# An attention kernel: TensorE's side pieces moved from fourteen places among the score products to seven

## The chip, the cores and the metric

One core of one Trainium2 chip runs the whole program. The metric is the device time in microseconds (us). Before the change it was 638.06 us (median of three runs, 631.62 to 641.48).

## The reference, cut to what matters

Sixteen batches of 256 tokens with 128 features pass an attention block and then a feed-forward block with experts.

```
h = layernorm(x) * (1 + ca) + sa                 # per batch
q, k, v = h @ wq + bq, h @ wk + bk, h @ wv + bv  # 16 heads of 8 features
p = softmax(q @ k.T / sqrt(8))                   # 256 x 256 for each head
x = x + ga * ((p @ v) @ wo + bo)
x = x + gb * ffn(layernorm(x) * (1 + cb) + sb)   # dense branch, six experts, and a
                                                 # rotation by expm(gens[0..3])
```

## The kernel before, in words

Every engine runs its own written-out program; semaphores join them. The attention part is a software pipeline over batches: `iterations` calls `step(b, f, u)` on each engine, for b from -4 to 15, with b = 1 to 12 in a hardware loop. In the step of batch b, TensorE computes for head n, in this order: the scores of batch b+1 (`scores`, L813) of which only the row maximum is taken, and the transposed scores of batch b (`scores_t`, L819), which are exponentiated. Each has two PSUM banks, used in turn by even and odd n. VectorE takes the row maximum out of the first (L1233), ScalarE the exponential out of the second (L611). TensorE starts head n only when both have finished head n-2.

These two pairs of matmuls of one head are called S(n) below; they use half of the array's rows each. Between them stand side pieces, each placed behind S(n) by the dictionary `SLOT`:

- X: `x_turn` (L850) transposes the normalised input of batch b+3; ScalarE's `x_modulate` makes h from it.
- QK and V: `qk` (L862) and `v` (L870) multiply that h; ScalarE's `qk_bias` (L626) and `v_evac` (L635) take the products out of PSUM.
- T1 and T0: `max_turn1`, `max_turn0` (L750) transpose the row maxima of heads 8 to 15 of batch b and of heads 0 to 7 of batch b+1; ScalarE's `max_evac1` and `max_evac0` (L585) take them out, and SyncE sends them by DMA into the score operands (L369).
- PV0 to PV3: `pv0`, `pv1`, `pv2`, `pv3` (L723), the probabilities of four heads times v; ScalarE's `o_evac` (L580) takes two of them out.
- OT1, OT0: `o_turn1`, `o_turn0` (L731) transpose that output; VectorE's `normalise1`, `normalise0` divide by the row sums.
- OB and PR: `o_back` (L738) transposes back, ScalarE's `o_back_evac` copies (L589), `project` (L745) multiplies by wo, VectorE's `residual` adds it to x (L1120).
- SQT and SQ: `square_turn` (L756) and `square` (L762) are one of 16 matrix squarings for expm; VectorE's `square_take` (L1133) takes the result.

VectorE also computes the layer-norm statistics of batch b+4 (`stats`, behind its maximum 3). GpSimd's program has no slots. Its order in a step is: split the row maxima of heads 8 to 15 of batch b into two parts (`split_max(b, u, 1)`, L438 and L440); wait for `qk_ok` and split q and k of batch b+3 (`split_qk`, L342 and L344); normalise the input of batch b+4 (L485, L487, L489, L491); split the maxima of heads 0 to 7 of batch b+1 (`split_max(b + 1, ..., 0)`, L438 and L440 again); wait for `y_done` of the batch before, gate wo and add the gated bias to x (L524, L526).

SyncE's order in a step is: the two DMAs of T1's maxima; the gate's DMA; eight DMAs of the split q and k, once `split_ok` has come (L376); the two DMAs of T0's maxima (L369). `stack_in` and `max_in` tell TensorE that they have landed; it waits for T0's maxima at S(0) of the next step, for T1's at S(8).

The wait that TensorE has ahead of T1 and T0, and the gpsimd lines that it rests on:

```
def max_transposes(b, r, bank):
    pe.wait_ge(max_split, 2 * b + r + 1)
...
if 0 <= f + 3 < BATCH:
    b3 = b + 3
    need(pool, qk_ok, b3 + 1)
...
if 0 <= f + 1 < BATCH:
    split_max(b + 1, (u + 1) % BUFS, 0)
```

The feed-forward part (`ffn`) follows with its own slots, which nothing here touches. In the steps of batches 13 to 15 the pieces X, QK and V are absent and pieces that prepare the feed-forward part are put in.

Of the kernel before, what the change touches and what calls it, by code (L numbers as in the profile page):

```python
# [39 lines left out]
TAYLOR = 10  # L40
# [20 lines left out]

SLOT = dict(

    x_turn=0, qk=2, max_turn1=2, pv3=1, o_turn1=4, v=5, pv0=6, o_back=8, project=9, pv1=10, max_turn0=11,
    square_turn=12, o_turn0=13, pv2=15, square=15,

    x_modulate=0, o_evac1=1, max_evac1=2, qk_bias=3, v_evac=6, o_back_evac=8, o_evac0=11, max_evac0=11,
    square_turn_evac=13,

    square_take=1, stats=3, normalise1=5, residual=10, square_due=14, normalise0=15,  # L70
)

CHUNK = dict(
# [17 lines left out]
def need(eng, sem, value):  # L91

    if not isinstance(value, int) or value > 0:
        eng.wait_ge(sem, value)
# [7 lines left out]
def build(nc, a, out):  # L102
    with ExitStack() as ctx:
        def sb(name, shape, dt=F32):
            return ctx.enter_context(nc.sbuf_tensor(name, shape, dt))

        def ps(name, shape):
            return ctx.enter_context(nc.psum_tensor(name, shape, F32))

        def sem(name):  # L110
            return ctx.enter_context(nc.semaphore(name))
# [51 lines left out]
        stats = sb("stats", [P, TPB, 6])  # L163
# [6 lines left out]
        qk = sb("qk", [P, 2, SEQ])  # L170
# [67 lines left out]
        my = ps("my", [P, 512])  # L238
# [17 lines left out]
        series_ok, rot_turned_sq, rot_t_sq_ok, square_done, square_steps, rot_ok = (  # L256
            sem(n) for n in ("series_ok", "rot_turned_sq", "rot_t_sq_ok", "square_done", "square_steps", "rot_ok"))
# [5 lines left out]
        v_ok, bo_sum_ok = (  # L263
            sem(n) for n in ("v_ok", "bo_sum_ok"))

        scores_done, row_max_ok, max_high_ok, max_split, max_turned, max_row_ok = (
            sem(n) for n in ("scores_done", "row_max_ok", "max_high_ok", "max_split", "max_turned", "max_row_ok"))
# [3 lines left out]
        o_norm, o_back_done, ot_ok, gated_ok, y_done, residual_ok = (  # L271
            sem(n) for n in ("o_norm", "o_back_done", "ot_ok", "gated_ok", "y_done", "residual_ok"))
# [62 lines left out]
        def squared(b):  # L335

            return b + 1
# [357 lines left out]
        def _(pe):  # L695
# [16 lines left out]
            def pv(b, u, g):  # L712

                r, i = g // 2, g % 2
                if g == 0:
                    pe.wait_ge(v_ok, b + 1)
                if i == 0:

                    need(pe, oraw_ok, 2 * b - 1 + r)
                pe.wait_ge(exp_done, 16 * b + 4 * g + 4)  # L720
                for t in range(TPB):
                    for j in range(4):
                        last = pe.matmul(pv_bank[r][VW * j:VW * (j + 1), 0:SEQ], v_blocks[:, u, t, 8 * r + 2 * j + i, :],  # L723
                                         prob[:, (4 * g + j) % 8, SEQ * t:SEQ * (t + 1)],
                                         start=(i == 0 and t == 0), stop=(i == 1 and t == TPB - 1))
                last.then_inc(pv_done, 1)

            def o_transposes(b, r, bank):
                pe.wait_ge(oraw_ok, 2 * b + r + 1)
                for t in range(TPB):  # L730
                    last = pe.transpose(bank[:, P * t:P * (t + 1)], o_raw[:, r, P * t:P * (t + 1)], ident[:])  # L731
                last.then_inc(o_turned, 1)

            def o_back(b):

                pe.wait_ge(o_norm, 2 * b + 2)
                for t in range(TPB):
                    last = pe.transpose(my[:, P * t:P * (t + 1)], o_tok[:, t, :], ident[:])  # L738
                last.then_inc(o_back_done, 1)

            def project(b, par):
                pe.wait_ge(ot_ok, b + 1)
                pe.wait_ge(gated_ok, b + 1)
                for t in range(TPB):
                    last = pe.matmul(mx[:, EMB * t:EMB * (t + 1)], o_t[:, P * t:P * (t + 1)], wo_gated[:, par], start=True, stop=True)  # L745
                last.then_inc(y_done, 1)

            def max_transposes(b, r, bank):
                pe.wait_ge(max_split, 2 * b + r + 1)
                pe.transpose(bank[0:2 * 8 * TPB, 0:P], max_parts[:, r].bitcast(F32).rearrange("p a h -> p (a h)"), ident[:]).then_inc(max_turned, 1)  # L750

            def square_turn(m, bank=pv_bank[0]):

                need(pe, rot_ok, m - 1)
                for g in range(NG):
                    last = pe.transpose(bank[:, P * g:P * (g + 1)], rot[:, g, :], ident[:])  # L756
                last.then_inc(rot_turned_sq, 1)

            def square(m, bank=pv_bank[0]):
                pe.wait_ge(rot_t_sq_ok, m)  # L760
                for g in range(NG):
                    last = pe.matmul(bank[:, P * g:P * (g + 1)], rot_t[:, g, :], rot[:, g, :], start=True, stop=True)  # L762
                last.then_inc(square_done, 1)
# [41 lines left out]
            def step(b, f, u):  # L805


                live, smax, pre, post = 0 <= f < BATCH, 0 <= f + 1 < BATCH, 0 <= f + 3 < BATCH, 0 <= f - 1 < BATCH
                b3, un, ul = b + 3, (u + 1) % BUFS, (u + 3) % BUFS
# [13 lines left out]
                for n in range(HEADS):  # L823
# [17 lines left out]
                    if n == SLOT["x_turn"] and pre:  # L841
# [7 lines left out]
                        for t in range(TPB):  # L849
                            last = pe.transpose(mx[:, P * t:P * (t + 1)], xhat[:, t, :], ident[:])  # L850
                        last.then_inc(x_turned, 1)
                    if n == SLOT["pv3"] and post:
                        pv(b - 1, ul, 3)
                    if n == SLOT["max_turn1"] and live:
                        need(pe, o_norm, 2 * b - 1)
                        if f == 0:
                            pe.wait_ge(max_row_ok, 1)
                        max_transposes(b, 1, my)
                    if n == SLOT["qk"] and pre:
                        pe.wait_ge(h_ok, b3 + 1)  # L860
                        for i, w in enumerate(w_qk[ul % 2]):
                            last = pe.matmul(mx[:, SEQ * i:SEQ * (i + 1)], w, h_t[:], start=True, stop=True)  # L862
                        last.then_inc(qk_done, 1)
# [14 lines left out]
                    if n == SLOT["pv0"] and live:  # L878
# [3 lines left out]

                            pe.wait_ge(rot_ok, squared(b - 1))
                        pv(b, u, 0)
                    if n == SLOT["o_back"] and post:
                        if pre:
                            pe.wait_ge(v_ok, b3 + 1)
                        else:
                            pe.wait_ge(max_row_ok, 2 * b + 2)
                        o_back(b - 1)  # L890
                    if n == SLOT["project"] and post:
                        project(b - 1, ul % 2)
                    if n == SLOT["pv1"] and live:
                        pv(b, u, 1)
                    if n == SLOT["max_turn0"] and smax:
                        if post:
                            pe.wait_ge(ot_ok, b)
                        else:
                            pe.wait_ge(v_ok, b3 + 1)
                        max_transposes(b + 1, 0, my)  # L900
                    if n == SLOT["o_turn0"] and live:
                        if smax:
                            pe.wait_ge(max_row_ok, 2 * b + 3)
                        else:
                            pe.wait_ge(ot_ok, b)
                        o_transposes(b, 0, my)
                    if n == SLOT["pv2"] and live:
                        if f == 0:
                            pe.wait_ge(series_ok, TAYLOR)
                        pv(b, u, 2)  # L910
                    if n == SLOT["square_turn"] and live and f < BATCH - 1:
                        if f == 0:
                            pe.wait_ge(series_ok, TAYLOR)
                        pe.wait_ge(oraw_ok, 2 * b + 1)
                        square_turn(squared(b))
                    if n == SLOT["square"] and live and f < BATCH - 1:
                        square(squared(b))
                    if (f, n) in SERIES_AT:
# [38 lines left out]
            def between():  # L957

                pe.wait_ge(gen_abs_ok, 1)
                pe.matmul(pv_bank[0][:], ones[:], gen_abs[:].rearrange("p g j -> p (g j)"), start=True, stop=True).then_inc(gen_sums_done, 1)  # L960

            iterations(pe, step, between)

            def m2(q, p, c):
# [467 lines left out]
```

## Time and profile before

| what | value |
|---|---|
| median of three runs | 638.06 us |
| the profiled execution | 627.5 us |
| its span | 625.6 us |
| TensorE busy | 539.1 us, 86% |
| VectorE busy | 452.3 us, 72% |
| ScalarE busy | 297.4 us, 48% |
| GpSimd busy | 210.8 us, 34% |
| chain that ended last | TensorE 64%, VectorE 19%, issue 7%, ScalarE 4% |
| mean granted TensorE clock | 0.953 of full speed |

The span is the time from the first to the last instruction of the profiled execution; 1.9 us lie around it. Busy shares are averages over a stage in which attention is computed and one in which the feed-forward part is. A matmul's end is modelled, so the start of the next instruction is the better clock. In a row of the timeline the bracket tells how long the engine stood idle before it and what ended that.

### The profile page before, as it was taken

What the parts mean: (1) busy time and instruction counts of PE and PEld (TensorE: products, weight loads), DVE (VectorE), ACT (ScalarE), POOL (GpSimd) and SP (SyncE); (2) the same over time, 40 slices, a digit from 0 to 9 for tenths busy, and PEclk for the clock granted to TensorE, in tenths of its full rate; (3) what the DMA queues carried; (4) which work ended last, traced back from release to release, by engine and by line L of the source; (5) the groups of instructions that cost most, each with busy time, mean ns of one, the idle gap of its engine ahead of it and who ended that gap; (6) DMA issues with size and microseconds to landing.
All of it is one profiled execution on the core that took longest, in us unless ns stands there. A gap on an engine that the chain in (4) does not pass through costs nothing.

```text
span 625.6 us, 13633 instructions
## 1 busy us (share of the span) xinstructions
PE 539.1 (86%) x4259; PEld 404.9 (65%) x4259; DVE 452.3 (72%) x1253; ACT 297.4 (48%) x583; POOL 210.8 (34%) x332
## 2 busy tenths in 40 slices
PE   2589898898988989888897998988899898888994
PEld 1367555555555555555554677878788787878983
DVE  6667776767676676667876647878777878787665
ACT  1214666656666666566663643334333333333331
POOL 7732433322333322333113004242424342424121
PEclk9969998989898899889997999999989999999798
DMA  8541222311222112221200100010101010101000
GB/s 244 180 114 42 62 78 80 78 42 49 69 78 77 44 44 68 78 77 48 66 12 2 37 1 0 2 43 2 42 2 42 0 42 0 42 0 42 1 18 17
DMA packets 31349, 30.65 MB, mean 49 GB/s; under 512 B 2967, under 2 KB 30148, under 8 KB 31188
## 3 DMA queue, kind: packets, MB, share of 16 engines
q1 hardware_dynamic: 31316, 30.23, 17.1%
q8 instruction: 18, 0.29, 0.2%
q14 instruction: 15, 0.12, 0.1%
HBM read 10.78 MB, written 2.14 MB: 21 GB/s over the span
## 4 chain that ended last, share of the span: by engine, by line
PE 64%; DVE 19%; issue 7%; ACT 4%; DMA 2%; POOL 2%; SPq 1%; ACTq 0%; DVEq 0%; POOLq 0%
PE smax L813 14%; PE pv L723 11%; PE st L977 9%; PE smax L994 8%; DVE v_blocks L1154 3%; DVE gen_t L1315 3%; DVE v_blocks L1308 3%; PE pv L762 3%; PE mx L862 2%; PE pv L773 2%; PE st L819 2%; PE mx L745 2%; ACT qk L626 2%; PE pv L756 1%; PE my L870 1%
## 5 line engine op out<-in xcount | busy, mean ns | idle before, releaser
L1233 DVE TENSOR_REDUCE row_max<-smax 128x2 f32<-128x512 f32 x256 | 173.0, 687 | 79.8 <-PE smax L813 75.7
L611 ACT ACTIVATE prob<-st 128x512 f32<-128x512 f32 x256 | 148.8, 598 | 117.2 <-PE st L819 116.1
L676 ACT ACTIVATE prob<-smax,vec_cols 128x512 f32<-128x512 f32 x128 | 88.0, 687 | 132.9 <-PE smax L994 132.9
L813 PE MATMUL smax<-stacks 60*128 60x256 f32 x512 | 124.5, 337 | 8.6 <-DVE row_max L1233 7.5
L819 PE MATMUL st<-stacks 62*128 62x256 f32 x512 | 123.8, 335 | 0.3 <-ACT prob L611 0.2
L994 PE MATMUL smax<-stacks 128*128 128x512 f32 x384 | 122.2, 427 | 0.0
L813 PEld LDWEIGHTS smax<-stacks 60*128 60x128 f32 x512 | 78.2, 197 | 61.3 <-DVE row_max L1233 30.4
L977 PEld LDWEIGHTS st<-ew_rot,prob 128*128 128x128 f32 x768 | 103.6, 197 | 8.6
L977 PE MATMUL st<-ew_rot,prob 128*128 128x128 f32 x768 | 104.2, 280 | 0.0
L819 PEld LDWEIGHTS st<-stacks 62*128 62x128 f32 x512 | 77.3, 195 | 2.4 <-ACT prob L611 1.3
L1308 DVE SCALAR_TENSOR_TENSOR v_blocks<-st,w_gate,v_blocks 128x128 f32<-128x128 f32 x192 | 54.0, 343 | 30.0 <-PE st L977 28.5
L723 PE MATMUL pv<-prob,v_blocks 128*32 128x256 f32 x1024 | 74.7, 413 | 0.0
L994 PEld LDWEIGHTS smax<-stacks 128*128 128x128 f32 x384 | 65.4, 196 | 6.4 <-issue 0.4
L438 POOL CAST max_parts<-row_max 128x16 fp32r<-128x16 f32 x32 | 6.3, 197 | 107.8 <-DVE row_max L1233 107.8
L723 PEld LDWEIGHTS pv<-prob,v_blocks 128*32 128x32 f32 x1024 | 28.0, 114 | 21.9 <-issue 4.1
L342 POOL CAST qk_parts<-qk 128x512 fp32r<-128x512 f32 x15 | 9.2, 610 | 85.1 <-ACT qk L626 84.5
L977 PEld LDWEIGHTS pv<-w_ffn,prob 128*128 128x128 f32 x256 | 33.5, 191 | 2.8
L977 PE MATMUL pv<-w_ffn,prob 128*128 128x128 f32 x256 | 33.7, 275 | 0.0
L445 POOL TENSOR_SCALAR ve<-mv 128x4 f32<-128x4 f32 x16 | 3.7, 228 | 81.6 <-DVE mv L1147 81.6
L461 POOL TENSOR_TENSOR h<-h,mod_b 128x512 f32<-128x512 f32 x8 | 10.2, 1279 | 61.0 <-DMA mod_b<-mod_dram 52.2
L1154 DVE TENSOR_SCALAR v_blocks<-h,mv,rs 128x128 f32<-128x128 f32 x32 | 28.9, 963 | 0.9 <-POOL rs L447 0.9
L862 PE MATMUL mx<-h_t,w_attn 128*128 128x256 f32 x64 | 19.6, 435 | 1.3 <-ACT h_t L616 1.3
(210 smaller groups left out, 739.8 us busy)
## 6 DMA issues: line engine op xcount, KB each, us to landing
stacks<-qk_parts SPq DMA_DIRECT2D x128, 128.0 KB, 2.4
mod_b<-mod_dram SPq DMA_DIRECT2D x16, 192.0 KB, 3.5
w_ffn<-in_w_ffn SPq DMA_DIRECT2D x1, 2051.0 KB, 16.4
gate_b<-mod_dram SPq DMA_DIRECT2D x16, 128.0 KB, 2.9
out<-prob SPq DMA_DIRECT2D x8, 256.0 KB, 2.5
stacks<-max_rows SPq DMA_DIRECT2D x64, 8.0 KB
w_attn<-in_w_attn SPq DMA_DIRECT2D x1, 768.0 KB, 6.2
x_keep<-in_x SPq DMA_DIRECT2D x1, 384.0 KB, 7.9
```

Of the source, the lines that this page charges most:

```text
L611: act.activation(prob[:, n % 8, :], st_bank[n % 2][:], ACT.Exp, scale=SCALE).then_inc(exp_done, 1)
L676: act.activation(hid[:, c % 4, :], smax_bank[c % 2][:], ACT.Gelu, bias=b1c[:, c:c + 1]).then_inc(gelu_ok, 1)
L723: last = pe.matmul(pv_bank[r][VW * j:VW * (j + 1), 0:SEQ], v_blocks[:, u, t, 8 * r + 2 * j + i, :], prob[:, (4 * g + j) % 8, SEQ * t:SEQ * ...
L762: last = pe.matmul(bank[:, P * g:P * (g + 1)], rot_t[:, g, :], rot[:, g, :], start=True, stop=True)
L813: return pe.matmul(smax_bank[n % 2][:, SEQ * t:SEQ * (t + 1)], q_stack[row:row + TERMS, un, m, P * t:P * (t + 1)], k_stack[row:row + TERMS ...
L819: return pe.matmul(st_bank[n % 2][:, SEQ * t:SEQ * (t + 1)], k_stack[row:row + TERMS + 2, u, m, P * t:P * (t + 1)], q_stack[row:row + TERM ...
L862: last = pe.matmul(mx[:, SEQ * i:SEQ * (i + 1)], w, h_t[:], start=True, stop=True)
L977: last = pe.matmul(bank[:, EMB * t:EMB * (t + 1)], hid[:, c % 4, P * t:P * (t + 1)], w, start=first and t == 0, stop=final, skip_group_che ...
L994: last = pe.matmul(smax_bank[c % 2][:], w1_parts[:, wi, P * c:P * (c + 1)], xn_parts[:, p, xi, :], start=i == 0, stop=i == 2)
L1154: last = dve.tensor_scalar(dst(t), src(t), mv2[:, k, t, 0:1], rs2[:, k, t:t + 1], ALU.subtract, ALU.mult)
L1233: dve.tensor_reduce(row_max[:, (u + 1) % 2, place(n, u + 1)[2], :], smax_bank[n % 2][:].rearrange("p (t k) -> p t k", t=TPB), AX_X, ALU.ma ...
L1308: last = dve.scalar_tensor_tensor(out=acc[:, p, t, :], in0=st_bank[e % 2][:, EMB * t:EMB * (t + 1)], scalar=w_gate[:, p, t, e:e + 1], in1= ...
```

## The change

It alters `SLOT` for TensorE, ScalarE and VectorE, the order of TensorE's pieces within a slot, and the semaphore waits that keep `my`'s users apart. GpSimd's and SyncE's programs are the same. In a step with all pieces TensorE's side pieces before stand behind S(0), S(1), S(2), S(4), S(5), S(6), S(8), S(9), S(10), S(11), S(12), S(13) and S(15), and now behind S(1), S(4), S(7), S(9), S(12), S(14) and S(15).

```diff
-    x_turn=0, qk=2, max_turn1=2, pv3=1, o_turn1=4, v=5, pv0=6, o_back=8, project=9, pv1=10, max_turn0=11,
-    square_turn=12, o_turn0=13, pv2=15, square=15,
-
-    x_modulate=0, o_evac1=1, max_evac1=2, qk_bias=3, v_evac=6, o_back_evac=8, o_evac0=11, max_evac0=11,
+    x_turn=1, max_turn1=1, pv3=1, qk=4, v=4, o_turn1=7, pv0=7, max_turn0=9, pv1=9, o_back=12, square_turn=12,
+    o_turn0=14, project=14, pv2=15, square=15,
+
+    x_modulate=1, max_evac1=2, o_evac1=3, qk_bias=5, v_evac=6, o_evac0=10, max_evac0=10, o_back_evac=12,
     square_turn_evac=13,
 
-    square_take=1, stats=3, normalise1=5, residual=10, square_due=14, normalise0=15,
+    square_take=1, stats=3, normalise1=8, square_due=14, residual=15, normalise0=15,
...
-                    if n == SLOT["o_back"] and post:
+                    if n == SLOT["max_turn0"] and smax:
                         if pre:
                             pe.wait_ge(v_ok, b3 + 1)
                         else:
                             pe.wait_ge(max_row_ok, 2 * b + 2)
-                        o_back(b - 1)
-                    if n == SLOT["project"] and post:
-                        project(b - 1, ul % 2)
+                        max_transposes(b + 1, 0, my)
                     if n == SLOT["pv1"] and live:
                         pv(b, u, 1)
...
+                    if n == SLOT["o_back"] and post:
+                        pe.wait_ge(max_row_ok, 2 * b + (3 if smax else 2))
+                        o_back(b - 1)
                     if n == SLOT["square_turn"] and live and f < BATCH - 1:
...
                         square_turn(squared(b))
+                    if n == SLOT["o_turn0"] and live:
+                        if post:
+                            pe.wait_ge(ot_ok, b)
+                        else:
+                            pe.wait_ge(max_row_ok, 2 * b + 3)
+                        o_transposes(b, 0, my)
+                    if n == SLOT["project"] and post:
+                        project(b - 1, ul % 2)
+                    if n == SLOT["pv2"] and live:
+                        if f == 0:
+                            pe.wait_ge(series_ok, TAYLOR)
+                        pv(b, u, 2)
```

In slot 1 the order is now X, T1, PV3, and in slot 9 T0, PV1.

## Rows read from the trace of the kernel before

**Rows 1.** Windows: stretch, length, then busy us of each engine, granted clock, DMA share, GB/s.

```profile
72.62:303.72 231.10, 209.41 (x1945) 129.54 (x1944) 161.24 (x336) 144.58 (x312) 71.72 (x144) 0.95 0.23 65
...
320.77:342.98 22.21, 16.78 (x153) 9.87 (x152) 15.49 (x40) 10.55 (x22) 5.71 (x10) 0.85 0.03 9
...
360.27:625.60 265.33, 230.29 (x1562) 208.82 (x1558) 200.74 (x723) 97.91 (x154) 87.90 (x82) 0.97 0.07 17
```

**Rows 2.** Windows, same columns: one loop step of each kind.

```profile
110.83:129.37 18.54, 16.60 (x163) 10.40 (x162) 13.42 (x28) 11.99 (x26) 5.94 (x12) 1.00 0.26 67
129.37:149.25 19.88, 18.12 (x165) 11.05 (x164) 13.50 (x28) 11.99 (x26) 5.99 (x12) 0.91 0.23 63
```

**Rows 3.** Timeline, TensorE: start us, us, engine, line, operation, count: S(6), PV0, S(7), OB.

```profile
117.96 0.38 PE L813 MATMUL smax<-stacks 60*128 60x256 f32 x1
...
118.39 1.07 PE L723 MATMUL pv<-prob,v_blocks 128*32 128x256 f32 x16
119.39 0.38 PE L813 MATMUL smax<-stacks 60*128 60x256 f32 x1
...
120.06 0.44 PE L738 MATMUL my<-ident,o_tok 128*128 128x128 f32 x2
```

**Rows 4.** Timeline, TensorE: X, T1, QK, OT1, V, PR, T0, SQT, SQ.

```profile
111.26 0.44 PE L850 MATMUL mx<-ident,xhat 128*128 128x128 f32 x2
...
113.49 0.29 PE L750 MATMUL my<-ident,max_parts 128*32 128x128 f32 x1
113.61 1.03 PE L862 MATMUL mx<-h_t,w_attn 128*128 128x256 f32 x4
...
116.52 0.44 PE L731 MATMUL mx<-ident,o_raw 128*128 128x128 f32 x2 [1.21 <-ACT qk L626]
...
117.32 0.71 PE L870 MATMUL my<-w_attn,h_t 128*128 128x128 f32 x4
...
121.38 0.71 PE L745 MATMUL mx<-wo_gated,o_t 128*128 128x128 f32 x4 [0.17 <-ACT o_t L589]
...
123.89 0.28 PE L750 MATMUL my<-ident,max_parts 128*32 128x128 f32 x1
...
124.95 0.66 PE L756 MATMUL pv<-ident,rot 128*128 128x128 f32 x4 [0.34 <-ACT o_raw L580]
...
128.28 1.16 PE L762 MATMUL pv<-rot,rot_t 128*128 128x128 f32 x8
```

**Rows 5.** Timeline, VectorE and ScalarE: maxima 7 to 9, exponentials 7 and 8, statistics.

```profile
115.72 0.48 DVE L1247 BATCH_NORM_STATS2 stats<-x_keep 128x6 f32 x2
...
119.93 1.98 DVE L1233 TENSOR_REDUCE row_max<-smax 128x2 f32<-128x512 f32 x3 [0.73 <-PE smax L813]
119.97 1.08 ACT L611 ACTIVATE prob<-st 128x512 f32<-128x512 f32 x2 [0.55 <-PE st L819]
```

**Rows 6.** Groups by line, loop steps: busy, mean ns, idle before and releaser.

```profile
L1133 DVE COPY_PREDICATED rot<-todo,pv 128x512 f32<-128x512 uint32 x12 | 8.7, 729 | 0.0
```

**Rows 7.** Timeline, ScalarE and GpSimd: from the bias on q and k to the split maxima.

```profile
115.63 0.83 ACT L626 ACTIVATE qk<-mx,vec_cols 128x256 f32<-128x256 f32 x2
...
116.66 0.61 POOL L342 CAST qk_parts<-qk 128x512 fp32r<-128x512 f32 x1 [6.04 <-ACT qk L626]
117.35 1.27 POOL L344 TENSOR_TENSOR qk_parts<-qk,qk_parts 128x512 fp32r<-128x512 f32 x1
...
121.05 0.20 POOL L438 CAST max_parts<-row_max 128x16 fp32r<-128x16 f32 x1
...
121.33 0.22 POOL L440 TENSOR_TENSOR max_parts<-row_max,max_parts 128x16 fp32r<-128x16 f32 x1
```

**Rows 8.** Timeline, SyncE's queue: split q and k, then T0's maxima.

```profile
118.64 5.11 SPq L376 DMA_DIRECT2D stacks<-qk_parts  x8
...
125.06 1.17 SPq L369 DMA_DIRECT2D stacks<-max_rows  x2
```

**Rows 9.** Timeline, TensorE, step of batch 14: behind its longest wait.

```profile
334.07 0.58 PE L813 MATMUL smax<-stacks 60*128 60x256 f32 x1 [3.86 <-DVE row_max L1233]
...
334.80 1.93 PE L723 MATMUL pv<-prob,v_blocks 128*32 128x256 f32 x16
```

More of the change, by code:

```diff
@@ L851, in step @@
                         last.then_inc(x_turned, 1)
-                    if n == SLOT["pv3"] and post:
-                        pv(b - 1, ul, 3)
                     if n == SLOT["max_turn1"] and live:
@@ L858, in step @@
                         max_transposes(b, 1, my)
+                    if n == SLOT["pv3"] and post:
+                        pv(b - 1, ul, 3)
                     if n == SLOT["qk"] and pre:
@@ L889, in step @@
                             pe.wait_ge(max_row_ok, 2 * b + 2)
-                        o_back(b - 1)
-                    if n == SLOT["project"] and post:
-                        project(b - 1, ul % 2)
+                        max_transposes(b + 1, 0, my)
                     if n == SLOT["pv1"] and live:
                         pv(b, u, 1)
[L895 to L910, printed above, removed]
+                    if n == SLOT["o_back"] and post:
+                        pe.wait_ge(max_row_ok, 2 * b + (3 if smax else 2))
+                        o_back(b - 1)
                     if n == SLOT["square_turn"] and live and f < BATCH - 1:
```

## The prediction

> **What bounds the kernel now.** I first cut the span into stages with the view of windows [rows 1]. The twelve full loop steps take 231.1 us, 19.26 each, and TensorE is busy 209.4 of them; VectorE has 161.2. The feed-forward stage, 265.3 us, is not touched. Then I cut the loop step by step. Five steps take 18.54 to 18.67 us at the full clock (2.4 GHz), seven take 19.53 to 19.97 with a mean granted clock of 0.91, that is with one stretch at 1.2 GHz (one of each kind in [rows 2]). The sum over twelve is 8.5 us more than twelve times 18.55, so a clock fall costs 1.2.
>
> Next, the timeline of TensorE in a full-clock step. A piece's cost is its row's time less 0.07, since a PV row says 1.07 and S(7) starts 1.00 behind it [rows 3]. An S alone between two pieces takes 0.43 (117.96 to 118.39), two in a row take 0.67 (119.39 to 120.06), so a second S costs 0.24 [rows 3]. **Going out and coming back therefore costs 0.19, about 0.2, on top of the work.** The pieces [rows 4]: X 0.37, T 0.21 (0.12 with QK right behind it), QK 0.96, V 0.64, OT and OB 0.37, PR 0.64, SQT 0.59, SQ 1.09, and PV 1.00. TensorE waits 1.21 us for the bias on q and k ahead of OT1, 0.34 for `o_raw` ahead of SQT, 0.17 ahead of PR [rows 4], and about 0.2 for a maximum. Pieces and waits make up the 18.5.
>
> Last, the engines that feed these pieces. A maximum starts 0.54 behind its S (119.39 to 119.93) and three take 1.98, so 0.66 each; S(n+2) can't start before that. An exponential starts 0.58 behind S and two take 1.08 [rows 5]. And GpSimd: its queue stands idle 6.04 us until the bias on q and k is done at 116.46 (115.63 + 0.83). Then it splits q and k, normalises the next input, and only then splits the maxima for T0, ending at 121.55 [rows 7]. **That is 5.1 us from `qk_ok` to the split maxima**, in a queue without a gap over 0.2. The maxima themselves (head 7 ends near 120.6, rows 5) are not what it waits for. Today T0 is issued at 123.89 [rows 4], 2.3 us later, so nobody sees it.
>
> **The change, part by part.** Merging. Thirteen places become seven in a full step (the seventh, behind S(15), was there): six fewer goings out, 6 x 0.19 = 1.15 us less of TensorE per step. The Trainium skill, TensorEngine Tiling (Array Packing), section Key Properties, has the rule that changing the tiling mode drains the engine. Counting modes (S on half the rows, PV and T with 32 columns, the rest full), a step has 28 changes before and 17 after; at half of 0.19 each the rule would give 1.05 instead of 1.15, and of the two I keep the rows.
>
> The waits that go. OT1 stands two S further behind the bias than before (bias in ScalarE's slot 5, OT1 behind S(7)), SQT two S behind `o_evac0`, so 1.21 shrinks to about 0.3 and 0.34 to zero; late next there is the exponential of head 5 plus the bias.
>
> The runs. Between the groups S now stand in pairs, and a pair meets the two banks: S(n+2) needs S(n) + 0.54 + 0.66 + 0.06. I wrote the step out from these rows (us from S(0), full clock). S(1) 0.34; X, T1, PV3 from 0.66, 1.5 long; S(2) 2.2, S(3) 2.5. VectorE has maxima 0, 1, then the squaring's copy of 0.73 [rows 6], and ends maximum 2 at 3.4; S(4) 3.45. QK and V 3.9 to 5.4; S(5) 5.4. The statistics (about 0.8 with their second half; rows 5 show the first) make maximum 4 end at 5.5 and maximum 5 at 6.6; S(6) 5.75, S(7) 6.65. Exponential 5 starts at 5.97 and the 0.83 of the bias half a us later: `qk_ok` at 7.3. OT1 7.36, PV0 7.7, S(8) 8.7, S(9) 9.05, and T0 is due at 9.4.
>
> **The wait that comes.** T0 needs the split maxima, and GpSimd's order is not changed. It gets q and k at 7.3 instead of 5.6 (before: 116.46 less 110.83) and hands over the maxima 5.1 later, at 12.4. T0 is due at 9.4, only OT1, PV0, S(8) and S(9), 2.1 us, behind `qk_ok`. **TensorE stands 3.0 us at T0 in every full step.** Behind T0 are PV1 and all later S; VectorE and ScalarE finish maximum and exponential 9 and then wait for S(10). Earlier work can't shorten this: the 5.1 and the 2.1 both start at `qk_ok`.
>
> The rest of the step: T0 and PV1 12.45 to 13.6; S(10), S(11) 13.95; maximum 10 holds S(12) to 14.9; OB and SQT end 16.15; S(13), S(14); OT0 and PR end 17.75 (ScalarE's copy of `o_t` comes just in time); S(15); PV2, SQ end at 20.3. A full-clock step so goes from 18.55 to 20.3, +1.75, and without the new wait it would be 17.3. Over twelve steps +21.0.
>
> The queues passed. SyncE's eight DMAs start with the second half of the split, 9.3, and take 5.1 [rows 8]; T0's maxima have left ScalarE near 15.2 and are sent at once, 1.2 us of issue and about as much to land, 17.6, against S(0) at 20.3. If T0 were on time they would be sent at 14.4 and land near 16.8 against 17.3: thin, but covered. The residual and PR, later by five slots, let GpSimd start gating at 17.8 for 1.2 us; its next split of maxima waits for maximum 15 (19.0) anyhow. X waits for the residual, some 3 us before it. These cost nothing; with the cover gone the DMA would cost S(0) up to 0.5 a step.
>
> The edges, estimates. Batch 0's step has six more matmul groups of the series in between: its T0 would wait about 2 us, and it saves about 1: +1. The step before it: +0.5. Batches 13 to 15 have no QK, GpSimd is free, so no such wait. Batch 14's 3.86 us [rows 9] ahead of S(10) gets T0 and PV1 in front of it: -2. Together -0.5.
>
> The clock. Today it falls behind the 1.21 wait in seven of twelve steps. A wait of 3.0 should bring it down in nearly all; behind the 3.86 one the PV took 1.93 instead of 1.07 [rows 9]. What follows T0 is a PV, S, OB, SQT. Bounds: no fall left, -8.5; a fall in each at 2.2 (two PV-like pieces slow), +18. I take ten or eleven falls at 1.0, so +2, as the rows nearest are the falls of today.
>
> Sum: +21.0 - 0.5 + 2 = +22.5. On the profiled execution, 627.5 us with 1.9 around the span, that is 650. The median of the runs is 10.6 above the profiled one, so I put it on the median: 660.6, told as **660**.
>
> **The rivals.** (A) The merged kernel gets what it is built for, faster: T0 doesn't wait. This would need GpSimd to hand over the maxima 2.1 us behind `qk_ok`, not 5.1. For it speaks only that the maxima are ready in time; against it, the queue's rows. The step would be 17.3, twelve times -1.25 = -15, no clock falls -8.5, edges -2: 638 - 25 = 613. Chance 0.06.
> (B) The wait comes but the clock doesn't fall behind it, since all else in the step is denser: -8.5 instead of +2, 650, or less if S goes faster than I wrote. It is within 2% at or below 650.8. For it: the longest other wait falls to 0.9. Against: rows 9. Chance 0.16.
> (C) The 3.0 us bring the low clock in every step, and for twice as long: +18 instead of +2, 676. Chance 0.13.
> (D) The pairs in the middle cost more: each of the five S that wait for a maximum by 0.3 more, 12 x 1.5 = +18 beside the wait, of which those ahead of `qk_ok` add in full: about 672. Chance 0.05. Forecast 0.60.
>
> **How the numbers follow.** About 2% of 638 is what a measurement here can tell from none. The forecast alone, with its clock term between the bounds, spans 650 to 670. 8 in 10 with B and C: 645 to 675. Faster 0.06 (A). Within 2%: B's 0.16 less its upper part, plus a bit of the forecast's lower edge, 0.15. Slower 0.79.
>
> **What would show it.** In the profile after: a row of T0 (L750, the second in a step) with about 3 us of idle released by GpSimd's `max_parts` L440, twelve times; the OT1 row's bracket at 0.1 to 0.5; full-clock steps of 20.3 and a PV right behind T0 at 1.9 in most; GpSimd's idle ahead of L342 longer by some 2 us, and none ahead of L438 for T0; two S in a row 0.67 where no maximum holds them. If T0 shows no wait, the prediction is wrong in its main step; if it does and the total is under 645, the clock or the merging is worth more than I gave it.

## The result: 7% slower, with the step as written out and the clock not

The changed kernel took 683.6 us (median of four runs, 675.1 to 686.4) against 635.3 us of the kernel before in the same comparison (631.6 to 641.5): ratio 1.074, 95% interval 1.058 to 1.089. The forecast was slower, 660, range 645 to 675. The sign and the wait came as written, the size was missed by more than the range allowed. The ratios here and below leave out executions over 1.5% above the fastest of their kernel, so they can differ from the ratio of two medians.

The head of the page after. TensorE is busy 560 us instead of 539 although it does the same work with fewer goings out; the clock line is what has changed most in the first half.

```profile
span 681.2 us, 13633 instructions
...
PE 560.2 (82%) x4259; PEld 429.8 (63%) x4259; DVE 450.5 (66%) x1253; ACT 294.0 (43%) x583; POOL 210.9 (31%) x332
...
PEclk9979958996797688679769879999998999979998
...
L750 PE MATMUL my<-ident,max_parts 128*32 128x128 f32 x32 | 10.0, 313 | 38.0 <-POOL max_parts L440 38.0
```

The last row is the group of T1 and T0 in the table of groups: 38.0 us idle in front of it, all ended by GpSimd's split maxima. Before, it had none.

The windows after (columns as in [rows 1]): the eleven loop steps from the X of batch 1's step to that of batch 12's, one step at the full clock, and the two steps behind it. The last three rows cut the first of these two at its parts: the wait at T0, T0 to PR, and what follows.

```profile
75.33:335.14 259.81, 207.64 (x1784) 138.00 (x1782) 145.33 (x309) 129.68 (x287) 65.47 (x132) 0.80 0.19 52
...
123.24:143.47 20.23, 15.38 (x164) 10.30 (x163) 13.55 (x27) 11.50 (x26) 5.77 (x12) 1.00 0.22 62
143.47:167.27 23.80, 19.14 (x163) 12.74 (x162) 13.43 (x29) 11.82 (x26) 6.13 (x13) 0.78 0.19 53
167.27:191.20 23.93, 19.11 (x164) 12.65 (x164) 13.14 (x28) 11.81 (x26) 5.96 (x12) 0.79 0.18 51
152.90:155.90 3.00, 0.03 (x2) 0.00 (x0) 1.57 (x4) 1.02 (x2) 2.53 (x7) 0.81 0.33 92
155.90:164.50 8.60, 8.19 (x49) 5.48 (x49) 3.50 (x7) 4.05 (x9) 0.00 (x0) 0.50 0.34 96
164.50:171.20 6.70, 6.08 (x68) 3.94 (x67) 4.65 (x10) 3.35 (x8) 1.56 (x4) 0.96 0.00 0
```

The same eleven steps took 212.55 us before, at a mean clock of 0.94:

```profile
73.06:285.61 212.55, 192.79 (x1784) 119.12 (x1782) 147.83 (x308) 132.59 (x286) 65.78 (x132) 0.94 0.23 63
```

So of the 55.6 us between the two spans 47.3 lie in these eleven steps. A full-clock step went from 18.54 [rows 2] to 20.23: 11 x 1.69 = 18.6. The rest is clock: 259.81 - 11 x 20.23 = 37.3 us after, 212.55 - 11 x 18.54 = 8.6 before, 28.7 more. (One of the eleven has the full clock, eight take 23.8 to 24.0, and the first two 25.7 and 22.9.) At a mean clock of 0.78 a step of 23.80 has 23.8 x 0.22 x 2 = 10.5 us at 1.2 GHz; a disturbed step before had 19.88 x 0.09 x 2 = 3.6 [rows 2]. The clock falls while TensorE stands at T0 (0.81 in those 3.0 us), is low through T0, PV1, OB, SQT, OT0 and PR (0.50), and back for PV2.

The wait itself, in the timeline (all engines) of the step of 167.27. It is the chain of [rows 7] 5.1 us long, begun later:

```profile
173.78 0.83 ACT L626 ACTIVATE qk<-mx,vec_cols 128x256 f32<-128x256 f32 x2
...
174.87 0.61 POOL L342 CAST qk_parts<-qk 128x512 fp32r<-128x512 f32 x1 [8.13 <-ACT qk L626]
175.11 1.07 PE L723 MATMUL pv<-prob,v_blocks 128*32 128x256 f32 x16
...
178.71 0.61 POOL L491 TENSOR_TENSOR xhat<-xhat,rstd 128x256 f32<-128x256 f32 x1
179.27 0.20 POOL L438 CAST max_parts<-row_max 128x16 fp32r<-128x16 f32 x1
179.55 0.22 POOL L440 TENSOR_TENSOR max_parts<-row_max,max_parts 128x16 fp32r<-128x16 f32 x1
179.82 0.39 PE L750 MATMUL my<-ident,max_parts 128*32 128x128 f32 x1 [2.98 <-POOL max_parts L440]
180.15 1.94 PE L723 MATMUL pv<-prob,v_blocks 128*32 128x256 f32 x16
```

The bias on q and k ends at 174.61, 7.3 us behind S(0). GpSimd, which stood idle for 8.13 us, hands over at 179.77. Only OT1 (174.75), PV0 (175.11) and S(8), S(9) are left to TensorE in between. The brackets in front of T0 in the twelve loop steps are 2.98 to 3.06, and 1.61 in the step of batch 0. PV1 behind it takes 1.94 where PV0 took 1.07.

### The profile page after: what moved, and what is told of

Read it like the earlier page. It is cut to its first block, busy times and chain, and to the rows that moved or that the text cites. A ratio compares the mean times of both kernels' runs of the same rounds, so it can differ in the third digit from the quotient of the medians.

```text
span 681.2 us, 13633 instructions
## 1 busy us (share of the span) xinstructions
PE 560.2 (82%) x4259; PEld 429.8 (63%) x4259; DVE 450.5 (66%) x1253; ACT 294.0 (43%) x583; POOL 210.9 (31%) x332
## 4 chain that ended last, share of the span: by engine, by line
PE 31%; DVE 16%; issue 3%; POOL 1%; ACT 0%; DVEq 0%; POOLq 0%; ACTq 0%
PE st L974 10%; PE smax L991 8%; DVE v_blocks L1151 3%; DVE gen_t L1312 3%; DVE v_blocks L1305 3%; PE pv L723 2%; DVE row_max L1230 2%; PE smax L813 2%; PE pv L974 1%; PE my L785 1%; PE st L819 1%; DVE st L1139 1%; PE pv L762 1%; PE mx L779 1%; PE mx L745 1%
## 5 line engine op out<-in xcount | busy, mean ns | idle before, releaser
L1230 DVE TENSOR_REDUCE row_max<-smax 128x2 f32<-128x512 f32 x256 | 168.6, 685 | 132.3 <-PE smax L813 131.7
L813 PE MATMUL smax<-stacks 60*128 60x256 f32 x512 | 122.5, 354 | 26.7 <-DVE row_max L1230 25.4
L813 PEld LDWEIGHTS smax<-stacks 60*128 60x128 f32 x512 | 84.9, 222 | 74.6 <-DVE row_max L1230 37.2
L819 PEld LDWEIGHTS st<-stacks 62*128 62x128 f32 x512 | 84.9, 222 | 2.7 <-ACT prob L611 1.2
L723 PE MATMUL pv<-prob,v_blocks 128*32 128x256 f32 x1024 | 80.7, 440 | 0.0
L524 POOL TENSOR_TENSOR wo_gated<-w_attn,gate_b 128x128 f32<-128x128 f32 x16 | 7.3, 457 | 133.2 <-PE mx L745 100.0
L750 PE MATMUL my<-ident,max_parts 128*32 128x128 f32 x32 | 10.0, 313 | 38.0 <-POOL max_parts L440 38.0
L750 PEld LDWEIGHTS my<-ident,max_parts 128*32 128x32 f32 x32 | 3.1, 98 | 41.4 <-POOL max_parts L440 38.5
```

Source lines behind the costliest of these rows:

```text
L813: return pe.matmul(smax_bank[n % 2][:, SEQ * t:SEQ * (t + 1)], q_stack[row:row + TERMS, un, m, P * t:P * (t + 1)], k_stack[row:row + TERMS ...
L819: return pe.matmul(st_bank[n % 2][:, SEQ * t:SEQ * (t + 1)], k_stack[row:row + TERMS + 2, u, m, P * t:P * (t + 1)], q_stack[row:row + TERM ...
L1230: dve.tensor_reduce(row_max[:, (u + 1) % 2, place(n, u + 1)[2], :], smax_bank[n % 2][:].rearrange("p (t k) -> p t k", t=TPB), AX_X, ALU.ma ...
```

## The experiments

Eleven further kernels ran on the chip. The kernel before had medians of 627 to 635 us in the four comparisons; each ratio is against its own, and medians of different comparisons can differ by that much without any change. The last two columns are of the profiled execution. A ratio within 2% of 1 is too near to be called faster or slower here: of the eleven, only the maxima behind q and k and the groups behind every second S are clearly faster than the kernel before.

| kernel | time, us (median) | ratio to before (95%) | eleven loop steps, mean us | clock there |
|---|---|---|---|---|
| before | 635.3, 630.0, 629.8, 627.1 | | 19.32 | 0.94 |
| changed | 683.6 | 1.074 (1.058 to 1.089) | 23.62 | 0.80 |
| T0's maxima first on GpSimd | 624.1 | 0.989 (0.983 to 0.995) | 18.82 | 0.98 |
| T0's maxima behind q and k | 612.8 | 0.973 (0.966 to 0.980) | 17.83 | 1.00 |
| the same order in the kernel before | 630.2 | 0.998 (0.994 to 1.001) | 19.43 | 0.94 |
| changed, three dummies ahead of T0 | 641.8 | 1.020 (1.013 to 1.026) | 20.28 | 1.00 |
| changed, one dummy ahead of T0 | 650.9 | 1.028 (1.016 to 1.039) | 20.51 | 0.98 |
| changed, two dummies behind S(10) | 686.4 | 1.094 (1.087 to 1.102) | 23.61 | 0.91 |
| changed, T0 back behind S(11) | 622.1 | 0.986 (0.975 to 0.997) | 18.76 | 0.96 |
| before, only OT1 later | 629.8 | 1.000 (0.994 to 1.006) | 19.94 | 0.94 |
| before, OT1, V, OB, PR moved | 624.1 | 0.989 (0.983 to 0.995) | 18.62 | 1.00 |
| a group behind every second S | 603.3 | 0.953 (0.943 to 0.962) | 17.46 | 1.00 |
| that, with the copy of T0 earlier | 603.7 | none given | 17.15 | 1.00 |

### Is it GpSimd's order?

Two places for the one call, with nothing else touched:

```diff
                 if 0 <= f + 1 < BATCH:
                     split_max(b + 1, (u + 1) % BUFS, 0)
# first:  ahead of "if 0 <= f + 3 < BATCH: ... need(pool, qk_ok, b3 + 1)" (split_qk)
# behind q and k: ahead of "if 0 <= f + 4 < ...: ... pool.wait_ge(stat_ok, b4 + 1)" (normalisation)
```

> The changed kernel, with GpSimd splitting T0's maxima ahead of the split of q and k instead of behind it and behind the normalisation. Theory G (the whole loss starts at GpSimd's order: T0 waits 3.0 us, and the low clock follows from that wait): T0's bracket is gone, a full-clock step takes about 17.3 us, the clock falls in few steps or none, and the time is 683.6 - 12 x (23.9 - 17.3) = about 604, faster than before the change. Rival S (the score products that stand in runs with VectorE's waits of 0.6 us between them bring the low clock by themselves): T0's wait is gone but the clock is low in most steps, step about 19 to 20, time 625 to 640. Rival Q (the split of q and k, now behind, makes SyncE's DMAs late for S(0)): an idle time of about 1 us in front of S(0), step over 18.5.

> The changed kernel, with GpSimd splitting T0's maxima between the split of q and k and the normalisation of the next input. By theory G T0 waits for 7.3 + 0.2 + 1.9 + 0.5 = 9.9 us against 9.4 when it is due: 0.5 us are left of 3.0, full-clock step about 17.8, clock falls rare, about 610. Rival S: the same 625 to 640 as with the first order. If the queue's last 2.5 us were not what T0 waits for, the wait stays near 3.0 and the time near 684.

> The kernel before the change, with the same move in GpSimd's program as in the run before this one (T0's maxima between the split of q and k and the normalisation). There T0 is issued 2.3 us behind its split maxima, so theory G says no difference, 635 within 1%. If the order of GpSimd's work is worth something by itself in either kernel, it shows here as a gain of over 1%.

Measured: 624.1, 612.8 and 630.2 us. With the maxima behind q and k the bracket in front of T0 is 0.48 to 0.58, a step 17.8, the clock 1.00 over all eleven steps: the expected 610 to 3 us. Timeline, TensorE, and the window of one step:

```profile
172.43 0.28 PE L750 MATMUL my<-ident,max_parts 128*32 128x128 f32 x1 [0.57 <-POOL max_parts L440]
...
163.07:180.86 17.79, 15.36 (x164) 10.29 (x163) 13.84 (x29) 11.48 (x27) 5.98 (x12) 1.00 0.26 68
```

The same move in the kernel before changes nothing. So the order matters only to the changed kernel: **the whole loss hangs on T0 coming due ahead of GpSimd**, and rival S (the runs of S bring the low clock) is out, for those runs are all still there.

With the maxima first, T0 has no wait from the second loop step on, yet those steps take 18.2 to 18.7 at the full clock, and not the 17.3 I expected. (The first takes 23.2 at a mean clock of 0.85, with 1.41 at T0; it brings the mean to 18.8.) Rival Q came. The timeline (all engines):

```profile
151.74 1.16 SPq L369 DMA_DIRECT2D stacks<-max_rows  x2
154.25 0.38 PE L813 MATMUL smax<-stacks 60*128 60x256 f32 x1 [1.46 <-DMA stacks<-max_rows]
```

S(0) stands 1.0 to 1.5 us, 1.46 in this row, for the DMA of T0's maxima. SyncE sends it behind the eight DMAs of q and k, and those now start later, since GpSimd waits for maximum 7 ahead of splitting q and k. The cover that the prediction called thin is gone. It was T0's maxima being split early that made their own DMA late.

### Is the rest the clock, and does it come from standing still?

Two kernels with dummy matmuls put into the time in which TensorE stands at T0:

```diff
                         else:
                             pe.wait_ge(max_row_ok, 2 * b + 2)
+                        if pre and live:
+                            for _ in range(3):        # one in the second kernel
+                                pe.matmul(my[:], ident[:], w_ffn[:, 0:512], start=True, stop=True)
                         max_transposes(b + 1, 0, my)
```

> The changed kernel, with three dummy matmuls of 128x128 by 128x512 fp32 (about 0.87 us each, into the bank that T0 then overwrites) ahead of T0 in every step with all pieces, so that TensorE works in the time in which it otherwise stands at T0. T0 itself comes no earlier (GpSimd hands over at 12.4). Theory K (the low clock costs the 3.6 us a step between 23.9 and 20.3, and it comes from TensorE standing still): step 20.3 to 20.5, mean granted clock near 1.0 in the loop, about 683.6 - 12 x 3.5 = 642. Rival S: the clock stays low in most steps, step 23 to 24, about 680, since the runs of S are as they were.

> The changed kernel with one dummy matmul (about 0.87 us) ahead of T0 instead of three: T0 comes at the same time, TensorE stands still about 2.1 us of the 3.0. Theory K (the low clock's cost grows with the time for which TensorE stands still in a step): between the 642 of three dummies and the 684 of none, about 655 to 670, with a low stretch in most steps that is shorter than the 10.2 us of the changed kernel. Rival: the cost comes all at once with any wait over 2 us, time 680 or above.

Three dummies: 641.8 us, the expected 642. T0 comes at the same time (a bracket of 0.20 to 0.29 us is left behind the dummies), and the step is a full-clock step, 20.2 to 20.4, every time. The timeline of the three dummies (2.84 us, each counted as two) and the windows of the eleven steps:

```profile
105.39 2.84 PE L892 MATMUL my<-w_ffn,ident 128*128 128x512 f32 x6
...
76.30:299.40 223.10, 199.58 (x1850) 124.65 (x1849) 151.09 (x309) 126.45 (x287) 65.50 (x132) 1.00 0.21 60
```

**This kernel computes what the changed one does plus 2.8 us of nothing in each step, and its eleven steps are 36.7 us shorter** (259.8 to 223.1; the medians, of two comparisons, are 42 apart). With the clock taken out, the wait alone costs 223.1 - 212.55 = 10.6 us over the eleven steps against the kernel before with its own clock falls.

One dummy: 650.9 us, below my 655 to 670. A bracket of 1.92 us is left in front of T0, but the steps take 20.51 on average; nine of the eleven are 20.2 to 20.4 and two 21.5 and 21.6. Neither theory had that: the low clock's cost does not grow in step with the time left standing. It is nearly gone with 1.9 us left (two falls of 1.2 to 1.3), and with 3.0 it is 37.3 us in ten steps. Most of the 9 us between one dummy and three lies outside the eleven steps, which differ by 2.6.

```profile
173.69 0.28 PE L750 MATMUL my<-ident,max_parts 128*32 128x128 f32 x1 [1.92 <-POOL max_parts L440]
...
79.40:305.10 225.70, 183.57 (x1807) 117.49 (x1805) 152.47 (x309) 126.42 (x287) 65.48 (x132) 0.98 0.21 60
```

### Why 10 us at 1.2 GHz and not 3?

```diff
                     if n == SLOT["pv1"] and live:
                         pv(b, u, 1)
+                    if n == 10 and live and pre and post:
+                        need(pe, o_norm, 2 * b)
+                        for _ in range(2):
+                            pe.matmul(mx[:], ident[:], w_ffn[:, 0:512], start=True, stop=True)
```

> The changed kernel with two dummy matmuls (0.87 us each at full clock) behind S(10), that is behind the wait at T0, which stays 3.0. It asks why the low stretch is 10.2 us long in every step and not 3.4 as before the change. Theory L (the low clock, once there, is held by how thin TensorE's work is between T0 and PV2): with 1.8 us more of work there the stretch shortens to 3.4 or 6.8, and the step, 22.1 at full clock, takes 23 to 24.5, about as long as without the dummies: 680 to 695. Rival H (the length is given by the wait alone): 10.2 stays, the dummies run at 1.2 GHz for 3.5 us, step about 27, 720 or more.

Measured: 686.4 us, theory L's range, and the step is 23.61 against 23.62: 1.9 us more work a step (1.98 in the row of the two dummies) and no more time. T0's bracket is 3.00 as in the changed kernel. The mean clock rises from 0.80 to 0.91, that is from 23.6 x 0.20 x 2 = 9.4 us of low clock a step to 4.2.

```profile
162.22 0.28 PE L750 MATMUL my<-ident,max_parts 128*32 128x128 f32 x1 [3.00 <-POOL max_parts L440]
...
163.87 1.98 PE L896 MATMUL mx<-w_ffn,ident 128*128 128x512 f32 x4
...
78.10:337.80 259.70, 212.01 (x1829) 127.37 (x1827) 146.11 (x309) 128.94 (x287) 65.70 (x132) 0.91 0.19 52
```

So more work behind the wait shortens the low stretch, with the wait as it was. A wait of 3.0 us needn't bring a fall either: the step of this first row has a mean clock of 1.00 and takes 21.67, and one of the changed kernel's eleven steps has the full clock too.

Thin work behind the wait is not all that sets the length. The kernel with one dummy has the same pieces behind T0, and there the low clock ends at S(12). Its windows, T0 to S(11) and S(12) to SQ in one of its two steps with a fall, then those of the changed kernel, T0 to S(11) and S(12) to S(15):

```profile
152.00:155.90 3.90, 3.40 (x26) 1.66 (x26) 0.78 (x2) 0.74 (x2) 0.05 (x1) 0.57 0.70 198
155.90:161.10 5.20, 5.20 (x52) 3.84 (x52) 4.58 (x9) 3.57 (x9) 1.35 (x3) 1.00 0.02 6
...
155.90:159.70 3.80, 3.41 (x25) 1.64 (x26) 0.76 (x2) 0.72 (x2) 0.00 (x0) 0.50 0.72 204
159.70:165.10 5.40, 5.38 (x28) 4.34 (x28) 2.75 (x6) 3.33 (x8) 0.32 (x1) 0.51 0.03 9
```

With the same pieces behind it, the fall lasts 21.5 x 0.08 x 2 = 3.4 us in the first and 10.5 in the second. What differs lies ahead of T0: a dummy, and 1.94 us of standing still instead of 3.00. So the length depends on both sides of T0, and how is not shown.

### One part undone: T0 back behind S(11)

```diff
-    ... max_turn0=9 ...  max_evac0=10 ...
+    ... max_turn0=11 ... max_evac0=11 ...
```

> The changed kernel with one part undone: T0 back behind S(11), as before the change, ScalarE's max_evac0 too; GpSimd as in the change. PV1, S(10), S(11) then stand ahead of the wait. Theory G: T0 waits from about 11.5 to 12.45, 1 us instead of 3.0, full-clock step 18.1, a low clock in fewer steps, 625 to 640. If the 3.0 us are moved and not shortened (T0 waits for something that comes with S), the wait stays above 2 and the time above 665.

Measured: 622.1 us, a little below the expected 625, and 1.4% below the kernel before, which is under the 2% that can be told here. The bracket at T0 is 0.93 or less, in this row from 11.6 to 12.5 us behind S(0) (165.13), and a full-clock step takes 18.0; five of eleven take 1.5 more, with a clock fall. T0 waits for a time and not for an S: **two slots for one transpose are 53 us in the eleven steps** (259.8 to 206.4).

```profile
177.65 0.28 PE L750 MATMUL my<-ident,max_parts 128*32 128x128 f32 x1 [0.93 <-POOL max_parts L440]
...
73.60:280.00 206.40, 179.67 (x1785) 119.32 (x1783) 148.96 (x309) 129.91 (x287) 66.11 (x134) 0.96 0.24 65
```

### What is merging worth, and what the waits?

The kernel before, first with OT1 alone moved:

```diff
-    ... o_turn1=4 ... normalise1=5
+    ... o_turn1=6 ... normalise1=7
```

> The kernel before the change, with one thing of the change done alone: OT1 moved from behind S(4) to behind S(6) (ahead of PV0), normalise1 of VectorE to its slot 7. Nothing is merged but OT1 with PV0; the bias on q and k is done by then, so the 1.21 us wait goes. Theory W (of what the merged kernel with GpSimd in order gains over the kernel before, the larger part is this wait and the clock falls behind it): full-clock step 18.54 - 1.2 = 17.3, no falls, 630 - 12 x 1.2 - 8.5 = 607, as fast as the merged one (612.8). Rival M (the gain is that of fewer goings out, 0.19 each): the wait turns up elsewhere, at VectorE's maxima or at OB, the step stays over 18.2 and the time is 620 to 630.

Measured: 629.8 us, no difference. The 1.21 us ahead of OT1 went and 1.12 us came ahead of OB, which now waits for VectorE's `normalise1`. That is the rival's outcome, and the kernel says nothing about merging. It does say something about falls. Five of its eleven steps have a mean clock of 0.92, and one, below, has 0.77, that is 22.74 x 0.23 x 2 = 10.5 us at 1.2 GHz, as long as in the changed kernel. No wait in that step is over 1.12 us, and TensorE works without a bracket from PV1 to SQ, the stretch of the second row.

```profile
169.17:191.91 22.74, 20.81 (x164) 12.78 (x162) 13.46 (x28) 12.31 (x26) 5.96 (x12) 0.77 0.19 53
180.76:191.40 10.64, 10.64 (x69) 6.42 (x67) 5.11 (x11) 4.38 (x9) 1.38 (x4) 0.52 0.16 47
```

Then the pieces behind were moved too:

```diff
-    x_turn=0, qk=2, max_turn1=2, pv3=1, o_turn1=4, v=5, pv0=6, o_back=8, project=9, pv1=10, max_turn0=11,
+    x_turn=0, qk=2, max_turn1=2, pv3=1, o_turn1=6, v=4, pv0=6, o_back=9, project=10, pv1=10, max_turn0=11,
# o_back_evac 8 -> 9, normalise1 5 -> 7, residual 10 -> 11
```

> The kernel before the change, its side pieces still in twelve places, with only the places moved at which TensorE waits: OT1 behind S(6) with PV0, V behind S(4), OB behind S(9), PR behind S(10) with PV1, and the copies that belong to them. Theory W (waits and the clock falls behind them decide; six fewer goings out are worth 1.1 us a step but the runs of S give as much back to VectorE's maxima): the 1.21 us ahead of OT1 goes and nothing over 0.4 takes its place, full-clock step 17.3 to 17.8, few or no clock falls in the loop, 605 to 615, level with the merged kernel with GpSimd in order (612.8). Rival M (merging itself is worth its 1.1 us a step): this kernel stays 1 us a step, 12 us, behind that one: 625.

Measured: 624.1 us, nearer to rival M's 625 than to theory W's 605 to 615. The clock stays at 1.00 over the eleven steps, so the falls of the kernel before are gone, but a step takes 18.6, as a full-clock step did before: 0.84 us ahead of S(6) and 0.58 in the run S(7) to S(9) take the place of the old wait.

```profile
172.53 0.38 PE L813 MATMUL smax<-stacks 60*128 60x256 f32 x1 [0.84 <-DVE row_max L1233]
...
73.30:278.10 204.80, 183.32 (x1786) 114.27 (x1782) 145.82 (x308) 131.65 (x286) 65.34 (x132) 1.00 0.24 66
...
73.60:269.70 196.10, 169.28 (x1784) 113.04 (x1782) 150.45 (x309) 126.46 (x287) 66.29 (x134) 1.00 0.25 69
```

(The first two rows are of this kernel, the last is of the merged kernel with T0's maxima behind q and k.) Both are at the full clock, so TensorE's busy time can be compared: 16.67 us a step against 15.39, 1.28 less; the step is 0.79 shorter (18.62 to 17.83). So of what TensorE saves, three fifths arrive. The 0.79 is not the price of merging alone, since the two kernels also differ in their waits and in GpSimd's order. Nor is it that of six places: this kernel has its pieces in eleven, not the twelve of the expectation, four more than the merged one.

### A version that beats both

A group behind every second S, with T0's maxima behind q and k on GpSimd:

```diff
-    x_turn=1, max_turn1=1, pv3=1, qk=4, v=4, o_turn1=7, pv0=7, max_turn0=9, pv1=9, o_back=12, square_turn=12,
-    o_turn0=14, project=14, pv2=15, square=15,
+    x_turn=1, max_turn1=1, pv3=1, qk=3, v=3, o_turn1=7, pv0=5, max_turn0=9, pv1=9, o_back=11, square_turn=11,
+    o_turn0=13, project=13, pv2=15, square=15,
# o_evac1 2, qk_bias 4, v_evac 5, o_back_evac 11, square_turn_evac 12, normalise1 7, residual 14
```

> The changed kernel with GpSimd splitting T0's maxima between q and k and the normalisation, and the groups spread so that one stands behind every second S: X T1 PV3 behind S(1), QK V behind S(3), PV0 behind S(5), OT1 behind S(7), T0 PV1 behind S(9), OB SQT behind S(11), OT0 PR behind S(13), PV2 SQ behind S(15), with the copies moved to match. Theory: what is left of waits in the 17.75 us step are three of 0.6 us where three S in a row meet the two banks, and 0.5 at T0; spread like this none of the four remains, TensorE's own work is 14.6, step 15.8 to 16.6, time 590 to 600. Rival: VectorE, with 13.4 us of work in a step, is then late in other places, and the step stays at 17 or above, time 605 or above.

> The kernel of the run with a group behind every second S, with ScalarE's copy of T0's maxima moved from its slot 10 to its slot 9, ahead of exponential 10. There OB waits 0.90 us for that copy. Theory: the wait goes, what follows moves up by 0.6 to 0.9, step 17.44 to about 16.7, 603 - 12 x 0.7 = 595. Rival: the maxima of the next heads or the exponentials (0.3 each today) take it over, step over 17.2, no difference that can be measured.

Measured: 603.3 us (599.2 to 613.2), ratio 0.953, and 603.7 us (594.2 to 605.6) with the copy moved. The steps are 17.46 and 17.15, not 16.2 and 16.7. The three waits of 0.6 went; in the first kernel 0.90 us ahead of OB, 0.30 at T0 and twice 0.3 for exponentials came, in the second OB's 0.90 became 0.39 ahead of SQT. In both, then, the waits moved to other places, as the rivals had it. The second gains 3.5 us in the eleven steps and the medians don't show it; what differs outside the loop between executions is as large.

```profile
173.72 0.44 PE L738 MATMUL my<-ident,o_tok 128*128 128x128 f32 x2 [0.90 <-ACT max_rows L585]
...
75.20:267.30 192.10, 172.23 (x1785) 112.79 (x1783) 144.33 (x309) 129.31 (x287) 65.85 (x133) 1.00 0.25 70
...
177.20 0.66 PE L756 MATMUL pv<-ident,rot 128*128 128x128 f32 x4 [0.39 <-ACT o_raw L580]
...
80.20:268.80 188.60, 174.05 (x1785) 112.64 (x1783) 144.24 (x309) 129.14 (x287) 65.95 (x132) 1.00 0.26 71
```

(Two rows of the first kernel, then two of the second.)

## Why the prediction missed, step by step

- **The wait at T0.** Forecast 3.0 us in each of twelve steps and about 2 in batch 0's; measured 2.98 to 3.06 and 1.61. The reason given, GpSimd's unchanged order, is what the two reorderings show.
- **The full-clock step.** Forecast 20.3, measured 20.23. `qk_ok` at 7.3 us, measured 7.3. Its version without the wait, 17.3, was met as 17.8 less the 0.5 still at T0.
- **Merging.** Forecast 1.15 us of TensorE a step, for thirteen places made seven (the title's fourteen is one too many). Measured in the busy time of a full-clock step: 16.60 [rows 2] to 15.38, 1.22 less. The sum came; its price per place is not shown. The kernel with its pieces in eleven places has two fewer than before and no less busy time (16.67), and part of the saving lies where pieces of a group follow each other, which the forecast didn't count: X takes 0.27 ahead of T1 instead of 0.37 ahead of an S, and V 0.54 behind QK instead of 0.64. The count by tiling modes that the Trainium skill's rule gave (TensorEngine Tiling (Array Packing), Key Properties) came to an estimate of 1.05. The trace follows it in part: behind QK, where the shape stays, V is a tenth cheaper, and OT1 ahead of PV0, where it changes, is not (0.37). But the tenth is also saved where X hands over to T1, which is a change of shape, and not from T1 to PV3 (0.21, as in front of an S), which is none.
- **The failed step: the clock term.** Forecast "ten or eleven falls at 1.0, so +2" net, with a bound of a fall in each step at 2.2, +18. Measured: a fall in ten of the eleven steps, at 3.7 us each on average, net +28.7. The number of falls was right and their length was not. I priced one by the falls of the kernel before, which last 3.6 us behind a wait of 1.21. Behind 3.0 us, 10.5 stay at 1.2 GHz in eight of the ten. More work behind the wait shortens that, and so does a shorter wait with a dummy ahead of it; why it is three times as long stays open. Rival C ("for twice as long") had 676, with 0.13; it was nearest, and it too was short by 8.
- **The bound.** It was read as "two pieces slow" from one row behind the 3.86 us wait [rows 9]. The window of that step was there too: 22.21 us at a mean clock of 0.85 [rows 1], so 22.21 x 0.15 x 2 = 6.7 us at 1.2 GHz, which can cost up to half of that, 3.3. A bound of 3.3 a step would have been +31 net and the range would have reached 690.
- **The base.** The sum gave 650 for the profiled execution, and 660 on the median of three, 10.6 above it. The profiled executions are 627.5 and 683.2, so the sum missed by 33 us, of which the clock term is 27 in eleven steps; the medians of the comparison, 635.3 and 683.6, show a miss of 24 since the 10.6 had been added.
- **DMA and the edges.** The DMA of T0's maxima cost nothing at a step of 20.2, as written, and nothing at 17.8 with the maxima behind q and k. It cost 1.0 to 1.5 us, more than the 0.5 given, where q and k were split last. The part ahead of the loop took 2.3 us more against 1.5 forecast; what lies behind the last X 6.1 more, of which one more loop step is about 4. That the tail would give 2 back was not seen.

Open: how the chip decides on the clock isn't told by these runs. A wait of 1.2 us brought it down in seven of twelve steps before the change, one of 1.9 behind a dummy in two of eleven, one of 3.0 in ten of eleven, and one of 1.0 to 1.5 in front of S(0), with the maxima first, in none of the ten steps behind the first.

## What to carry to other kernels

When work is moved earlier on one engine, look up the slowest queue that prepares it and count from that queue's own trigger: here 5.1 us of GpSimd behind `qk_ok` against 2.1 us of TensorE, both visible before the change. A wait on TensorE costs its length and then the clock, and the second can be more than the first (3.7 us behind 3.0); don't price it by the falls of another wait in another place, but let the range reach to the longest low stretch on record and beyond. And when a kernel turns out slower than its parts, try the order of the helper queue first: here one call moved turned 1.074 into 0.973.

## What the chip showed that I had not expected

Idle time filled with useless matmuls made the kernel faster: 2.8 us of them in each step took 36.7 us off eleven steps (259.8 to 223.1). Behind a wait, 1.9 us of extra matmuls a step changed the step by 0.01 us (23.62 to 23.61), as they paid for themselves in clock. And 1.9 us of standing still behind a dummy cost next to no clock where 3.0 cost 3.7 us in each step where it fell. A fall can also be long behind a short wait: 10.5 us at 1.2 GHz in a step whose longest wait was 1.12.
